# The slot list of a routed FFN: each block's product made by POOL instead of VectorE

## The edit

In the slot list POOL makes `list_hi` of each block, with the same shapes and buffers, while VectorE makes `list_lo`. VectorE tells POOL by a semaphore (`pos_ok`) that the inputs are there. TensorE waits for one semaphore of each engine per block. Two semaphores of a branch for unsorted inputs are folded into two others; that branch is not entered with these inputs.

```diff
             pool (before the gathers of the FFN):
+            pool.wait_ge(S["pos_ok"], 1)
+            for n in range(NBLK):
+                wins, j = slice(n * BLK, (n + 1) * BLK), n % 2
+                if n >= 2:
+                    pool.wait_ge(S["list_ps"], n - 1)
+                nc.gpsimd.tensor_tensor(list_hi[:, j, :, :, :], pick_row[:, wins, :].unsqueeze(3).to_broadcast([P, BLK, NE, CT]),
+                                        oh_tile[:, wins, :].unsqueeze(2).to_broadcast([P, BLK, NE, CT]), ALU.mult).then_inc(S["hi_in"], 1)
             vector:
             then(nc.vector.tensor_tensor(oh_tile, iota_r[:, 0:CT].unsqueeze(1).to_broadcast([P, NW, CT]),
                                          pos_hi[:, :].unsqueeze(2).to_broadcast([P, NW, CT]), ALU.is_equal))
+            dve.sem_inc(S["pos_ok"], 1)
 
             for n in range(NBLK):
...
                 nc.vector.tensor_tensor(list_lo[:, j, :, :], iota_r[:, :].unsqueeze(1).to_broadcast([P, BLK, P]),
                                         pos_lo[:, wins].unsqueeze(2).to_broadcast([P, BLK, P]), ALU.is_equal).then_inc(S["list_in"], 1)
-                nc.vector.tensor_tensor(list_hi[:, j, :, :, :], pick_row[:, wins, :].unsqueeze(3).to_broadcast([P, BLK, NE, CT]),
-                                        oh_tile[:, wins, :].unsqueeze(2).to_broadcast([P, BLK, NE, CT]), ALU.mult).then_inc(S["list_in"], 1)
             dve.wait_ge(S["list_ps"], NBLK)
             tensor:
             for n in range(NBLK):
-                pe.wait_ge(S["list_in"], 2 * (n + 1))
+                pe.wait_ge(S["hi_in"], n + 1)
+                pe.wait_ge(S["list_in"], n + 1)
                 for i in range(BLK):
                     last = nc.tensor.matmul(list_bank[:, 0:NE * CT], list_lo[:, n % 2, i, :],
```

More of the change, by code:

```diff
@@ L433, in build @@
                      out_done3 rep_idx rep_got rep_free rep_relok
-                     rep_sel rep_ps rep_added rep_bad rep_all rep_dst_in rep_stat rep_cv rep_bn rep_var rep_h rep_turn rep_feat rep_lg rep_gl w_conv root_ok bn_ok zeroed rows_out marks_ok marks_out list_in list_ps list_ok xh_ok row_id rep_rows w_small w_in0 w_in1 xt_in0 xt_in1
+                     rep_sel rep_ps rep_added rep_bad rep_all rep_dst_in rep_stat rep_cv rep_bn rep_var rep_h rep_lg rep_gl w_conv root_ok bn_ok zeroed rows_out marks_ok marks_out list_in hi_in pos_ok list_ps list_ok xh_ok row_id rep_rows w_small w_in0 w_in1 xt_in0 xt_in1
                      aggst_ok conv_ps x1_ok var_ok lnb_ok h_ok hT_ps hT_ok logit_ps gate_taken gate_in gate_out
@@ L1337, in _ @@
                                             rstd2[:, bass.ds(w, 1)], shift2[:, bass.ds(w, 1)], ALU.mult, ALU.add).then_inc(S["rep_h"], 1)
-                    dve.wait_ge(S["rep_turn"], w + 1)
-                    nc.vector.tensor_copy(h_feat[:, 0, 0, :, :], bank[0][:, 0:D].rearrange("p (k c) -> p k c", k=KD)).then_inc(S["rep_feat"], 1)
+                    dve.wait_ge(S["rep_cv"], w + (GROUPS * NW + 1))
+                    nc.vector.tensor_copy(h_feat[:, 0, 0, :, :], bank[0][:, 0:D].rearrange("p (k c) -> p k c", k=KD)).then_inc(S["rep_stat"], 1)
                     dve.wait_ge(S["rep_lg"], w + 1)
@@ L1759, in _ @@
                         last = nc.tensor.transpose(bank[0][:, k * P:(k + 1) * P], h_tile[:, 0, 0, k * P:(k + 1) * P], ident[:, :])
-                    last.then_inc(S["rep_turn"], 1)
-                    pe.wait_ge(S["rep_feat"], w + 1)
+                    last.then_inc(S["rep_cv"], 1)
+                    pe.wait_ge(S["rep_stat"], w + (GROUPS * NW + 1))
                     for k in range(KD):
```

## What the kernel has to compute

```python
idx = jnp.argmax(probs, axis=-1)
one_hot = jax.nn.one_hot(idx, E, dtype=jnp.float32)
pos = (jnp.cumsum(one_hot, axis=0) * one_hot).sum(-1).astype(jnp.int32) - 1
kept = pos < C
pos_safe = jnp.where(kept, pos, C)
buf = jnp.zeros((E, C, D), dtype=h.dtype).at[idx, pos_safe].set(x, mode='drop')
hmid = jax.nn.relu(jnp.einsum('ecd,edf->ecf', buf, w1) + b1[:, None, :])
ybuf = jnp.einsum('ecf,efd->ecd', hmid, w2) + b2[:, None, :]
```

## The kernel as it stood

| | before |
|---|---|
| median of 3 runs | 2870.63 us (2869.07 to 2872.88) |
| the profiled execution | 2865.53 us, its span 2864.0 us |
| PE / PEld busy | 1944.2 us (68%) / 1686.3 us (59%) |
| DVE busy | 1421.7 us (50%) |
| ACT busy | 589.1 us (21%) |
| POOL busy | 1752.0 us (61%) |
| the slot list: first comparison starts | 2036.6 us |
| the slot list: VectorE takes up the sum | 2069.11 us |

### Its profile

How to read it: one execution, slowest core, us unless ns; L and a number is a source line. 1 busy time by engine, 2 the same in 40 slices (tenths; PEclk the granted TensorE clock), 3 DMA queues, 4 the chain that set the end, 5 groups by cost and what they waited for, 6 DMA issues and landing times. The chain is left out here.

```text
span 2864.0 us, 40279 instructions
## 1 busy us (share of the span) xinstructions
PE 1944.2 (68%) x12106; PEld 1686.3 (59%) x12107; DVE 1421.7 (50%) x3832; ACT 589.1 (21%) x1063; POOL 1752.0 (61%) x1791
## 2 busy tenths in 40 slices
PE   2000266677667767767767788887499699799974
PEld 1000244476447646755756778876387588688764
DVE  7637978814762464264262145553734244344422
ACT  0055410021002101201202123332032232233221
POOL 0686057777777777777777777774045544544355
PEclk7555589999899999999999989998799899899987
DMA  8110623365336535644646677774212212212211
GB/s 227 40 34 29 175 87 101 99 206 181 101 100 207 180 102 155 211 122 144 209 136 193 195 213 224 216 221 126 81 39 67 69 38 66 68 38 66 63 39 30
DMA packets 231939, 350.56 MB, mean 122 GB/s; under 512 B 38888, under 2 KB 165128, under 8 KB 231620
## 3 DMA queue, kind: packets, MB, share of 16 engines
q0 software_dynamic: 79808, 198.30, 24.2%
q1 hardware_dynamic: 151796, 149.91, 17.7%
q10 hardware_dynamic: 144, 0.20, 0.0%
HBM read 296.73 MB, written 56.40 MB: 123 GB/s over the span
## 5 line engine op out<-in xcount | busy, mean ns | idle before, releaser
L648 POOL DMA_INDIRECT arena<-z_table,arena x1248 | 1220.7, 978 | 476.9 <-issue 368.7
L1599 PE MATMUL bank<-arena 128*128 128x128 f32 x4992 | 691.3, 297 | 221.1 <-issue 104.9
L1599 PEld LDWEIGHTS bank<-arena 128*128 128x128 f32 x4992 | 644.8, 208 | 285.6 <-issue 261.6
L1167 DVE TENSOR_TENSOR nodes<-nodes,bank 128x256 f32 x312 | 131.6, 422 | 818.1 <-PE bank L1599 813.2
L1812 PE MATMUL bank<-arena 128*128 128x256 f32 (+1 forms) x1472 | 329.4, 383 | 25.0 <-issue 18.3
L1824 PE MATMUL bank<-arena 128*128 128x256 f32 (+1 forms) x1472 | 326.1, 379 | 0.0
L709 POOL DMA_INDIRECT out<-arena x128 | 130.6, 1020 | 314.3 <-DVE arena L1484 302.4
L1812 PEld LDWEIGHTS bank<-arena 128*128 128x128 f32 x1472 | 282.1, 195 | 65.9 <-issue 27.5
L765 ACT ACTIVATE arena<-arena 128x512 f32<-128x512 uint16 (+1 forms) x125 | 135.4, 1086 | 833.9 <-DVE arena L1189 483.3
L1824 PEld LDWEIGHTS bank<-arena 128*128 128x128 f32 (+1 forms) x1472 | 272.5, 187 | 40.4 <-issue 1.0
L1610 PE MATMUL bank<-arena 128*128 128x490 bf16 x496 | 155.1, 396 | 203.7 <-DVE arena L1178 203.7
(11 more groups left out here) (296 smaller groups left out, 1789.6 us busy)
## 6 DMA issues: line engine op xcount, KB each, us to landing
arena<-z_table SPq DMA_DIRECT2D x120, 512.0 KB
arena<-z_table,arena POOLq DMA_INDIRECT x1248
arena<-in_L_ffn_w SPq DMA_DIRECT2D x16, 1024.0 KB, 8.9
z_table<-nodes SPq DMA_DIRECT2D x14, 896.0 KB, 7.4
x_rows<-nodes SPq DMA_DIRECT2D x98, 128.0 KB
arena<-in_x SPq DMA_DIRECT2D x48, 256.0 KB, 3.5
out<-nodes SPq DMA_DIRECT2D x96, 128.0 KB
nodes<-in_x SPq DMA_DIRECT2D x12, 896.0 KB, 10.0
```

Of the source, the lines that this page charges most:

```text
L648: nc.gpsimd.indirect_dma_start(gath[:, slot, t, :], None, z_table, bass.IndirectOffsetOnAxis(ap=src_idx[:, tile_at:tile_at + 1], axis=0)). ...
L1167: nc.vector.tensor_tensor(where, where, agg_bank[step % AB][:, 0:D].rearrange("p (k c) -> p k c", k=KD), ALU.add).then_inc(S["agg_added"], 1)
L1599: last = nc.tensor.matmul(agg_bank[i][:, k * P:(k + 1) * P], gath[:, i, t, k * P:(k + 1) * P], sel[:, i, t, :], start=(t == 0), stop=(t == ...
```

## A guess before measuring

The prediction took VectorE, at 2.01 us a block, to bound the slot list. With reads excluding each other, 1.1 us more for about twelve blocks made 13 us, and it forecast 2882.5 us, range 2869 to 2890.

## Timing with the edit

Run time stayed within half a per cent, up by 0.26%.

| | before | after |
|---|---|---|
| median | 2868.25 us (27 runs) | 2874.79 us (27 runs) |
| ratio of after to before | | 1.0026, 95% interval 1.0020 to 1.0032 |
| the profiled execution | 2865.53 us, span 2864.0 us | 2868.28 us, span 2866.8 us |
| first comparison starts | 2036.6 us | 2032.2 us |
| VectorE takes up the sum | 2069.11 us | 2070.31 us |

The kernel became 0.26% slower, some 7.5 us by the ratio, while the two medians differ by 6.5 us. (The median of before is from more runs than in the table ahead of the prediction.) Two of the 27 runs of after, at 3103.69 and 5304.46 us, ran in a slower state, and the ratio compares fast runs alone. The stage itself grew by 5.6 us in the two traces. The profiled execution of after reached the stage 4.4 us earlier than that of before, in the graph layer that the change doesn't touch, and took 1.6 us longer behind it.

The account below looks back on a forecast made before the run.

Parts of the forecast that it names:

- What bounds the stage: Slot list, 32 us: TensorE waits for VectorE, 2.01 us a block; TensorE's floor 1.83 us, so at best 2 us saved.
- The idle time of 19.0 us: Slot list: TensorE sat idle 19.0 us until VectorE's products were there, taken as showing that it waits for VectorE.
- POOL's product by itself: Slot list, 896 columns on POOL: estimated 2.0 us, so 2.0 to 2.15 us a block, 0 to 2 us longer over the stage.
- its other side: Slot list: POOL reads without hindrance, 1.8 us or less per block, TensorE's pace rules, and the time ends at 2868.5 us.
- The exclusion: Slot list: POOL and VectorE, each reading two operands from SBUF at the same time, may exclude each other's reads.
- The likeliest case: Slot list: reads exclude each other, a block costs the sum, 3.1 us, 1.1 us more for about twelve blocks, 13 us.
- The price of a block: Slot list with reads excluding each other: 1.05 us comparison plus 2.05 us product, 3.1 us a block.
- a partial exclusion: Slot list: reads of POOL and VectorE exclude each other only in part, costing 5 to 8 us.
- Both engines were released by TensorE's end of a block: Slot list: one event, TensorE's end of a block, releases both POOL and VectorE, so they read at the same time.
- The total: Whole kernel: 2882.5 us, range 2869 to 2890; chances faster 0.06, same 0.31, slower 0.63.
- The early blocks: Start of the slot list: the first two blocks lose less, since TensorE was slow there, granted clock 0.52.

## Looking back

### Why the prediction held in its direction and its range, and where the sum was off

The main cause: in each block of seven windows POOL's product (`list_hi`) and VectorE's comparison (`list_lo`), each with two operands in SBUF, held each other up when they ran at the same time. Made to take turns, the product takes 1.70 us and the comparison 1.09 us. Overlapped, as the change has them, they took 2.54 and 1.53 us, and a block went from 2.01 to 2.50 us. When nothing but one operand of the comparison was moved to PSUM, both were back at 1.70 and 1.09 us though they still overlapped, a block took 1.83 us, and the time was 0.9991 of the kernel before (0.9982 to 1.0000), where the change as made has 1.0026.

**What bounds the stage: right.** The prediction said that TensorE waited for VectorE, whose two operations made a block of 2.01 us, and that TensorE's 1.83 us was the floor, so that at best some 2 us were to be had. The run with the PSUM operand reached just that floor: 1.83 us a block, and a median 2.3 us below that of the kernel before beside it. The idle time of 19.0 us that the prediction named as a sign of this wait was mostly something else: 16.6 us of it lay ahead of the stage's first matmul. And the stage of the PSUM run was 3.7 us shorter in its trace (28.75 us for 32.5), not 2: ten blocks of 0.18 us make 1.8 us, and the rest lies in the first blocks, where TensorE's granted clock was 0.71 over the first 8.4 us and 0.52 in the kernel before.

**POOL's product by itself: too long.** It was estimated at 2.0 to 2.15 us, from a two-input operation on 98 columns of 392 ns and a fixed part set at 190 ns. It took 1.70 us with nothing beside it. The two casts that the prediction lists (270 ns for 98 columns, 287 for 128) give a fixed part of some 214 ns, and with that the same sum comes to 1.84 us; the 392 ns and the 1.70 us together give 1.64 ns a column and 232 ns fixed (an estimate from two points). The conclusion drawn from it, that POOL alone could be no faster than VectorE's two operations, was wrong with it: 1.68 us a product is below TensorE's 1.83 us. The prediction held just this for its other side, in which POOL reads without hindrance and TensorE sets the pace, and priced it at 2868.5 us, 2 us below the kernel before; the PSUM run measured 2.3 us below, with an interval that reaches up to no gain.

**The exclusion: right for these two operations.** The likeliest case of the prediction said that the reads exclude each other. The first pair of the change shows it: both started at 2032.21 us, the product ran its undisturbed 1.69 us, and the comparison took 2.63 us. In a steady block the comparison starts at 2042.75 us while the previous product still runs until 2043.30, and ends 1.53 us later; the next product, begun at 2043.30, takes 2.54 us. The comparison is 0.44 us longer than alone, which is the 0.55 us until the running product ends but for 0.11; the next product is 0.84 us longer than alone, which is the 0.98 us until the comparison ends but for 0.14. The forecast rested on an assumption here: in the first 8.40 us of the stage POOL was busy for 0.00 us before the change. The runs show it for these two instructions. Overlapped with two operands in SBUF on each side, the comparison takes 1.53 us and the product 2.54; in turns they take 1.09 and 1.70, and overlapped with one operand of the comparison in PSUM again 1.09 and 1.70.

**Where nothing was held up.** The trace of the kernel before has overlaps of two-operand operations ahead of the slot list, and they show no loss. POOL raises 98 columns to a power (L622, L633), with two operands in SBUF, and meanwhile VectorE runs two-operand operations of 128x896 from SBUF (L992, L1083):

```profile
159.27 16.11 POOL L622 TENSOR_TENSOR rstd<-var,neg_half 128x98 f32<-128x98 f32 x1
160.80 1.09 DVE L992 TENSOR_TENSOR arena<-arena,node_id 128x896 f32<-128x896 f32 x1 [5.38 <-DMA arena<-dst_rows,arena]
...
255.27 16.08 POOL L633 TENSOR_TENSOR dinv<-deg,neg_half 128x98 f32<-128x98 f32 x1 [12.46 <-DVE deg L1069]
...
256.27 4.10 DVE L1083 TENSOR_TENSOR arena<-nodes,r_rows 128x896 f32<-128x896 f32 x4
```

VectorE's operations kept their 1.09 us (four in 4.10 us), and did not wait for POOL's 16 us. So two operands on each side are not enough for a loss. What sets these slow power operations apart from the product was not tested.

**The price of a block: 3.1 us forecast, 2.50 us measured.** This is the term that was mis-sized, by 0.60 us. The forecast added 1.05 us for the comparison and 2.05 us for the product. No run shows a block of 3.1 us: it took 2.50 us with both engines at once, and 2.98 us when they took turns. The spans measured alone add up to 2.79 us, 0.31 us less. The other 0.29 us is that neither waited for all of the other's span: 0.11 us and 0.14 us as above, and 0.04 us by which one product's record reaches into the next. Why neither waits for all of the other's span was not measured. Ten steady blocks at 0.50 us each make 5.0 us, and the three ahead of them 0.65 us together, the 5.6 us by which the stage grew; the prediction had 13 us. The prediction also gave 5 to 8 us for a partial exclusion, and the measured size falls there; the mechanism does not: it is the full wait, with a shorter product. Both engines were released by TensorE's end of a block, as it said, only in the pair at 2038.2 us, after 0.84 us of waiting on VectorE and 1.83 us on POOL. From its fourth product on POOL never waited, busy for 27.59 of 27.60 us.

**The total.** 2874.79 us lies in the range of 2869 to 2890, 7.7 us below the point of 2882.5. 2.4 us of this distance come from the start: the forecast set out from a median of 2870.63 us in three runs, and 27 runs gave 2868.25. Between the stage's 5.6 us and the 6.5 to 7.5 us of the whole (the ratio's interval is 5.7 to 9.2 us) one to two microseconds have no instruction to their name. With the product back on VectorE and all else as in the change, the ratio was 0.9998 (0.9990 to 1.0007), so they aren't shown to come from the rest of the change. A part may be chance: behind the first gather of the FFN, the profiled executions took between 793.0 and 796.1 us with no order by kernel. This was not settled.

**The early blocks.** That the first blocks lose less fits: the three blocks ahead of the steady ones lost 0.65 us in all, where three steady ones lose 1.5. But the clock may have a share in it, since the two traces differ there. In the kernel before the granted clock stood at 0.50 from 2036.6 to 2044.5 us, 7.9 us into the stage, and at 1.00 only from 2045.0 us. In the change it was 0.51 over the first 5.8 us and 1.00 from 2038.0 us on. In both, TensorE had been nearly idle before the stage (2.2 us busy in the 16.6 us before it, 2.1 us in the change) and then worked without a break until the clock rose. So the 5.6 us may hold some help from an earlier rise; how much, and whether the change or chance brought it, one trace of each can't tell.

### What to carry to other kernels

Splitting two elementwise operations between VectorE and GpSimd need not be parallel work if each reads two operands from SBUF: here a block got longer, 2.50 us for 2.01. Before such a move, see where each operand lies; putting one small constant operand of VectorE's instruction into PSUM freed both engines and turned a loss of 0.26% into a time no longer than before (ratio 0.9991, 0.9982 to 1.0000). In a trace, look for an instruction whose duration spreads though its shape stays the same, as the comparison here from 1093 ns (minimum) to 1534 ns (median) and the product from 1689 to 2542. When the two were made to take turns, they took 1093 and 1697 ns: here the minimum was the cost alone, and the rest came from running at the same time.

### What was not expected of the hardware

- One engine kept its undisturbed time and the other waited for it, in either order: at the start of the stage, where both started at 2032.21 us, the product took 1.69 us and the comparison 2.63; later, where the comparison started 40 ns ahead (2038.19 and 2038.23 us), it took 1.09 us, and the product 2.60. In the steady blocks each is held up by the one of the other engine that began before it (1.53 us for 1.09, 2.54 for 1.70). GpSimd's power operations of 16.1 us on 98 columns did not hold VectorE up: its operations beside them took 1.09 us.
- The product of 896 columns with two broadcast operands took 1.70 us on GpSimd, 1.6 times the 1.08 us that VectorE needs for it.
- An operand in PSUM cost VectorE nothing here: 1.09 us with it as without.
